# Two layers' mixtures of experts: a feed-forward tile's side work in other thirds, and expert weights loaded at another time

**Profile.** How to read it: one execution, slowest core, us unless ns; L and a number is a source line. 1 busy time by engine, 2 the same in 40 slices (tenths; PEclk the granted TensorE clock), 3 DMA queues, 4 the chain that set the end, 5 groups by cost and what they waited for, 6 DMA issues and landing times.

```text
span 621.9 us, 12912 instructions
## 1 busy us (share of the span) xinstructions
PE 481.4 (77%) x4999; PEld 313.1 (50%) x4999; DVE 394.9 (63%) x1109; ACT 273.1 (44%) x538; POOL 257.0 (41%) x312
## 2 busy tenths in 40 slices
PE   4978898993258998587886888855769999888872
PEld 1762344562137996243442434433547777666630
DVE  2676454589753673566465466666799777888712
ACT  2144556642021206526634666642634556555503
POOL 4511352232450211224447431465641577667623
PEclk9976999995597999699997999986779999999967
DMA  8990000025381002400000000000123122440141
GB/s 304 416 378 11 2 3 3 2 58 148 72 254 28 3 3 89 198 2 2 2 1 2 4 2 3 20 31 27 39 62 106 52 73 84 140 158 31 40 152 67
DMA packets 20221, 47.78 MB, mean 77 GB/s; under 512 B 5248, under 2 KB 9216, under 8 KB 19200
## 3 DMA queue, kind: packets, MB, share of 16 engines
q1 hardware_dynamic: 16576, 39.57, 19.0%
q0 software_dynamic: 3584, 7.38, 3.5%
HBM read 30.66 MB, written 16.14 MB: 75 GB/s over the span
## 4 chain that ended last, share of the span: by engine, by line
PE 52%; DVE 17%; ACT 9%; issue 8%; POOL 6%; DMA 5%; SPq 1%; POOLq 0%; ACTq 0%; DVEq 0%
PE big L821 12%; PE big L774 6%; PE one L821 5%; ACT pool L1509 5%; PE big L573 5%; PE big L554 3%; PE one L590 3%; DVE PT L1040 3%; POOL xd L1815 2%; DMA pool<-xw,few 2%; PE one L491 2%; POOL pool L1853 2%; PE big L899 1%; DMA rows<-in_rows 1%; DVE stats L930 1%
## 5 line engine op out<-in xcount | busy, mean ns | idle before, releaser
L821 PE MATMUL big<-poolr 128*128 128x512 f32 (+1 forms) x216 | 73.8, 425 | 19.5 <-issue 13.6
L1760 POOL TENSOR_SCALAR veps<-mv 128x2 f32<-128x2 f32 (+1 forms) x36 | 8.3, 230 | 179.1 <-DVE mv L933 167.6
L1033 DVE TENSOR_REDUCE mx<-big 128x16 f32<-128x1024 f32 x32 | 39.2, 1224 | 48.4 <-PE big L554 48.3
L1825 POOL DMA_INDIRECT y<-qs,few x56 | 61.8, 1103 | 17.1 <-issue 15.0
L1509 ACT ACTIVATE pool<-qs,constants 128x512 f32<-128x512 f32 x96 | 61.0, 709 | 3.0 <-DVE qs L1008 3.0
L1704 ACT ACTIVATE pool<-big 128x512 f32<-128x512 f32 (+1 forms) x54 | 32.2, 598 | 64.0 <-PE big L821 61.4
L573 PE MATMUL big<-pool 64*64 64x512 f32 x384 | 52.4, 621 | 8.8 <-ACT pool L1509 5.3
L1779 POOL TENSOR_SCALAR pool<-pool,constants 128x512 f32<-128x512 f32 x64 | 43.0, 690 | 31.5 <-PE big L554 30.9
L821 PEld LDWEIGHTS big<-poolr 128*128 128x128 f32 (+1 forms) x216 | 39.6, 192 | 31.8 <-issue 16.0
L1544 ACT ACTIVATE PT<-big 128x1024 f32<-128x1024 f32 x32 | 32.6, 1020 | 35.1 <-PE big L578 35.1
L1371 DVE TENSOR_TENSOR pool<-pool,big 128x512 f32<-128x512 f32 (+1 forms) x54 | 36.9, 682 | 16.3 <-ACT pool L1704 16.3
(11 more groups left out here) (268 smaller groups left out, 1074.8 us busy)
## 6 DMA issues: line engine op xcount, KB each, us to landing
xd<-rl SPq DMA_DIRECT2D x1, 7540.0 KB, 36.4
w<-in_w_gu SPq DMA_DIRECT2D x1, 4416.0 KB, 20.2
PT<-xd SPq DMA_DIRECT2D x14, 260.0 KB, 3.2
pool<-in_w_down SPq DMA_DIRECT2D x2, 1536.0 KB, 12.8
w<-in_w_gu SPq DMA_DIRECT2D x1, 2816.0 KB, 9.7
vbd<-in_w_gu SPq DMA_DIRECT2D x7, 352.0 KB, 3.1
vbd<-y SPq DMA_DIRECT2D x4, 512.0 KB, 5.4
vbd<-in_w_gu SPq DMA_DIRECT2D x1, 1728.0 KB, 10.5
```

The source lines that it names most:

```text
L821: last = mm(o, weights[a_], data[b_], start=start and i == 0, stop=stop and i == len(PASSES) - 1)
L1033: v.tensor_reduce(mx[:, r % 2, :], slot_of[L, "m", r][:].rearrange("p (h k) -> p h k", h=H), X, ALU.max)\
L1825: g_.indirect_dma_start(out=y2, out_offset=bass.IndirectOffsetOnAxis(ap=dest[:, k, i:i + 1], axis=0), in_=yb[k % 2][:, i, :], in_offset=No ...
```

**Old kernel.**

- time, median of 3 runs: 619.58 us (619.15 to 620.53)
- the profiled execution's own time: 623.69 us
- its span in the trace: 621.9 us
- TensorE (PE) matmuls busy: 481.4 us, 77%
- VectorE (DVE) busy: 394.9 us, 63%
- ScalarE (ACT) busy: 273.1 us, 44%
- GpSimd (POOL) busy: 257.0 us, 41%

**Reference program.**

```python
# layer 0: 64 experts, top 8 of each token, 32 places per expert
topk_p, topk_i = jax.lax.top_k(probs, TOP_K)
dispatch = dispatch.at[flat_e, pos].set(x_rep, mode='drop')
g = jax.nn.silu(jnp.einsum('ech,eih->eci', dispatch, w_gate))
u = jnp.einsum('ech,eih->eci', dispatch, w_up)
y = jnp.einsum('eci,ehi->ech', g * u, w_down)
# layer 1: a shared expert, and the top 2 of 7 routed ones
out = shared_out
for e in range(E_ROUTED):
    out = out + w[..., e:e + 1] * _expert(x, rg[e], ru[e], rd[e])
# _expert(h, g, u, d) = (silu(h @ g.T) * (h @ u.T)) @ d.T, 128 -> 352 -> 128
```

**Change tried.** In the first mixture, SyncE asks for the first half of the down weights once the cross-attention's score maxima are done, for the second part of the up weights (`moe_upb`) once the cross-attention's last values are done and the first rows are written, and for the second half of the down weights before the routing weights are written. Nothing waits for the second group of gathers any more.

In the last feed-forward, outside the first shared tiles, the next tile's tokens are turned in and split at the first third (`c == 0`) rather than the second. The weights of the next tile are split in two parts, gate and up, then down, at different thirds, with a semaphore for each. A finished tile is scaled out at the second third, copied out of PSUM at the third one, and turned back a tile later at the first. SyncE loads each later block of tokens ahead of one load of weights instead of behind it.

```diff
@@ -843,6 +843,8 @@
                 k, e = CUTS[c][1], weights_of(n)
                 if c == 0:
                     take(pe, "one", ("ffn.acc", n), "ffn.acc_sb", n + 1, at=n % 2)
+                if c == 0:
+                    pe.wait_ge(S("ffn.dn_split"), splits_for(n))
                 if low_by_pool(n, c):
                     pe.wait_ge(S("ffn.h_pool"), nth(n) + 1)
                 else:
@@ -873,11 +875,13 @@
                         w = [wgt[:, u * I1 + r0:u * I1 + r0 + k] for wgt in (whigh[e], wlowr[e][0])]
                         last = passes(o[0:k, u * 512:u * 512 + 512], w, [xs[n % 2][:, i, :] for i in range(2)], True, True)
                     last.then_inc(S("ffn.gu_psum"), 1)
-                if c == 1 and n + 1 in ROUTED_AT:
+                if c == 0 and n + 1 in ROUTED_AT:
                     turn_in(n + 1)
                 if 2 <= j:
                     down(j - 2)
-                if c == 2 and n >= 1:
+                if c == 0 and 2 <= n < NTILE:
+                    turn_back(n - 2)
+                if c == 2 and n == NTILE - 1:
                     turn_back(n - 1)
 
             def ffn():
@@ -1324,14 +1328,17 @@
                     if g >= 1:
                         start_stage(after("moe"), g - 1)
 
-            def split_low(k):
+            def split_low(k, parts=("gu", "dn")):
 
                 gu, dn = wlow[k] if k < E1 else (wraw[k % 2][:, 0:2 * I1], wraw[k % 2][:, 2 * I1:])
                 e = k if k < E1 else k - R1
                 gur, dnr = wlowr[e]
-                dve.wait_ge(S("ffn.w_high"), k + 1)
-                v.tensor_tensor(gur, gu, whigh[e][:, 0:2 * I1].bitcast(F32), ALU.subtract)
-                v.tensor_tensor(dnr, dn, whigh[e][:, 2 * I1:].bitcast(F32), ALU.subtract).then_inc(S("ffn.w_split"), 1)
+                if "gu" in parts:
+                    dve.wait_ge(S("ffn.w_high"), 2 * k + 1)
+                    v.tensor_tensor(gur, gu, whigh[e][:, 0:2 * I1].bitcast(F32), ALU.subtract).then_inc(S("ffn.w_split"), 1)
+                if "dn" in parts:
+                    dve.wait_ge(S("ffn.w_high"), 2 * k + 2)
+                    v.tensor_tensor(dnr, dn, whigh[e][:, 2 * I1:].bitcast(F32), ALU.subtract).then_inc(S("ffn.dn_split"), 1)
 
             def x_low(n):
 
@@ -1376,12 +1383,19 @@
                     v.tensor_tensor(hp[c][0:k, 1, :], h_full[c][0:k], hp[c][0:k, 0, :].bitcast(F32), ALU.subtract).then_inc(S("ffn.h_low"), 1)
                 if j == 4:
                     share_out()
-                if c == (2 if n in first_ones else 0):
+                if n in first_ones:
+                    if c == 1:
+                        x_low(n + 1)
+                    elif c == 2:
+                        for q in splits_at(n):
+                            split_low(q)
+                else:
+                    if c == 0 and n + 1 < NTILE:
+                        x_low(n + 1)
                     for q in splits_at(n):
-                        split_low(q)
-                if c == 1 and n + 1 < NTILE:
-                    x_low(n + 1)
-                if c == 0 and n - 2 in SHARED_AT:
+                        if c >= 1:
+                            split_low(q, ((), ("gu",), ("dn",))[c])
+                if c == 1 and n - 2 in SHARED_AT:
                     shared_in(n - 2)
 
             def ffn():
@@ -1632,7 +1646,7 @@
                     xT_out("moe", g)
                     start_stage(after("moe"), g)
 
-            def split_high(k):
+            def split_high(k, parts=("gu", "dn")):
 
                 if k < E1:
                     if k == 0:
@@ -1646,8 +1660,10 @@
                     act.wait_ge(S(f"ffn.raw{k % 2}"), 32 * ((k - E1) // 2 + 1))
                     act.wait_ge(S("ffn.d_psum"), 3 * (ROUTED_AT[e - 1] + 1))
                     gu, dn = wraw[k % 2][:, 0:2 * I1], wraw[k % 2][:, 2 * I1:]
-                a(whigh[e][:, 0:2 * I1], gu, ACT.Copy)
-                a(whigh[e][:, 2 * I1:], dn, ACT.Copy).then_inc(S("ffn.w_high"), 1)
+                if "gu" in parts:
+                    a(whigh[e][:, 0:2 * I1], gu, ACT.Copy).then_inc(S("ffn.w_high"), 1)
+                if "dn" in parts:
+                    a(whigh[e][:, 2 * I1:], dn, ACT.Copy).then_inc(S("ffn.w_high"), 1)
 
             def x_high(n):
 
@@ -1702,14 +1718,19 @@
                 if j >= 2:
                     act.wait_ge(S("ffn.gu_read"), j - 1)
                 a(sil[j % 2][0:k, :], slot_of["ffn.gu", j][0:k, 0:512], ACT.Silu).then_inc(S("ffn.silu"), 1)
-                if c == 0 and n - 2 in ROUTED_AT:
+                if c == (1 if n in first_ones else 0) and n + 1 < NTILE:
+                    x_high(n + 1)
+                if n in first_ones:
+                    if c == 2:
+                        for q in splits_at(n):
+                            split_high(q)
+                else:
+                    for q in splits_at(n):
+                        if c != 1:
+                            split_high(q, (("gu",), (), ("dn",))[c])
+                if c == 1 and n - 2 in ROUTED_AT:
                     y_out(n - 2)
-                if c == (2 if n in first_ones else 0):
-                    for q in splits_at(n):
-                        split_high(q)
-                if c == 1 and n + 1 < NTILE:
-                    x_high(n + 1)
-                if c == 1 and n >= 1:
+                if c == (1 if n == NTILE - 1 else 2) and n >= 1:
                     acc_out(n - 1)
 
             def ffn():
@@ -1928,15 +1949,15 @@
                     for b2 in range(2):
                         sp.dma_start(rows[b2][:, c0 * G:c1 * G, D:D + E0], wn[64 * b2:64 * b2 + 64, c0 * G:c1 * G]).then_inc(S("moe.rows"), 16)
 
-                write_rows(0, NC - 1)
+                sp.wait_ge(S("x.m_psum"), NP * XORD["x0"] + NP)
+                sp.dma_start(wd0[0:I0, 0:E0 // 2], d["w_down0"][:, 0:E0 // 2]).then_inc(S("ld_moe_down"), 16)
                 sp.wait_ge(S("attn.pv_done"), NP * ORD["x0"] + NP)
                 load("iota", iota16, d["iota16"])
+                write_rows(0, NC - 1)
+                load("moe_upb", w0b, d["w_gu0"][:, EW:])
                 write_rows(NC - 1, NC)
-                sp.dma_start(wd0[0:I0, 0:E0 // 2], d["w_down0"][:, 0:E0 // 2]).then_inc(S("ld_moe_down"), 16)
+                sp.dma_start(wd0[0:I0, E0 // 2:], d["w_down0"][:, E0 // 2:]).then_inc(S("ld_moe_down2"), 16)
                 write_weights(0, NC)
-                sp.wait_ge(S("moe.xg1"), 4 * 16)
-                load("moe_upb", w0b, d["w_gu0"][:, EW:])
-                sp.dma_start(wd0[0:I0, E0 // 2:], d["w_down0"][:, E0 // 2:]).then_inc(S("ld_moe_down2"), 16)
 
             def ffn():
                 def x_in(k, at):
@@ -1948,6 +1969,7 @@
                 def weights_in(k, e):
                     if k >= 2:
                         sp.wait_ge(S("ffn.w_split"), E1 + k - 1)
+                        sp.wait_ge(S("ffn.dn_split"), E1 + k - 1)
                     sp.dma_start(wraw[k % 2][:, 0:2 * I1], d["w_gu1"].rearrange("p e g i -> p e (g i)")[:, e, :]).then_inc(S(f"ffn.raw{k % 2}"), 16)
                     sp.dma_start(wraw[k % 2][:, 2 * I1:], d["w_down1"].rearrange("p e c h -> p e (c h)")[:, e, :]).then_inc(S(f"ffn.raw{k % 2}"), 16)
 
@@ -1962,10 +1984,11 @@
                     weights_in(k, bass.ds(experts[k], 1))
                 for e in range(2, R1):
                     x_in(e, xd_blocks[:, 4 * e, :])
-                for k in range(MORE):
+                x_in(R1, xd_blocks[:, bass.ds(blocks[0], 1), :])
+                for k in range(1, MORE):
                     x_in(R1 + k, xd_blocks[:, bass.ds(blocks[k], 1), :])
-                    if k + 2 < MORE:
-                        weights_in(k + 2, bass.ds(experts[k + 2], 1))
+                    if k + 1 < MORE:
+                        weights_in(k + 1, bass.ds(experts[k + 1], 1))
                 for k in range(2):
                     sp.wait_ge(S(f"ffn.y_scattered{k}"), 16 * G * (R1 + MORE) // 2)
                 rows = y2[0:2 * NT].rearrange("(p n r) h -> p (n r h)", n=NP, r=2)
```

**Forecast.** The prediction took idle stretches of TensorE, in the first mixture and the late feed-forward tiles, as the time to win: 619.6 - 7.8 - 7 = 604.8 us, stated as 604.5, between 599 and 611.

**After the run.** Faster: a run takes 1.3% less time than it did.

The changed kernel takes 611.88 us (median of 4 runs, 610.15 to 613.43) against 620.06 us before (4 runs, 619.15 to 621.16): a ratio of 0.9868, 95% interval 0.9836 to 0.99. That is 8.2 us faster; 604.5 was forecast, within 599 to 611.

The account below looks back on a forecast made before the run.

Parts of the forecast that it names:

- The loads: First mixture: moving both weight loads ahead of the gathers ends TensorE's 6.33 us wait and slow matmuls; 7.8 us in all.
- The feared cost: First mixture: the routing weights' write might land late behind the moved loads; 1 us was allowed for it.
- The 1 us set against it: First mixture: 1 us taken off the gain in case the routing weights' write lands late behind the loads.
- 2.5 was said: First mixture, matmuls behind the wait: 1.5 us from slow ones, perhaps another 1 us from short ones beside them.
- The feed-forward: Seven late tiles of the last feed-forward: TensorE's waits of 1.17 us shrink, some waiting stays; 7 us gained.
- The step that failed: Late feed-forward tiles: next tile's low half ahead of the split, split spread over two thirds, should end each 1.17 us wait.
- VectorE's load: Late feed-forward tiles: VectorE would stand at 94% if all 8.2 us went, so some waiting stays and 7 us is counted.
- The slower outcome: Gathers start 6 us late, seven early tiles wait 1.17 us each, late ones gain nothing: about 626 us; slower given 0.03.

**Why the prediction was right in its first half and wrong in its second.**

The change has two parts, forecast at 7.8 and 7 us, together from 619.6 to 604.5 us. It brought 8.2 us: 620.06 to 611.88. The main cause of the gain is the first part: the first mixture's weight loads no longer share the DMA engines with the gathers of its tokens. With the loads moved alone the kernel took 612.66 us, against 620.90 for the kernel before beside it. The second part, the last feed-forward's side work in other thirds, brought nothing: that stage took 196.78 us before and 196.83 after. (Two traces of the same feed-forward can differ by 2 us: with the loads moved alone it was 194.58.)

**The loads: right, the sum in part by luck.** The prediction said that TensorE's 6.33 us wait for the third group of gathered tokens would go, with some slow matmuls behind it, 7.8 us in all. The wait went, and from the first gather to the mixture's last matmul 73.68 us became 65.91, which is 7.77 us. The feared cost, that the routing weights' write would land late behind the loads, didn't show: the gathers start right behind the list of tokens, as before. The 1 us set against it was thus not needed, but another loss took its place. The work behind the wait became 2.87 us shorter (7.21 to 4.34 us, at a granted clock of 1.00 of full speed instead of 0.57), where 2.5 was said; the matmuls ahead of it became 1.46 us longer (3.31 to 4.77 us, at 0.64 instead of 1.00), behind a wait of about 3.1 us for VectorE that both kernels have. What lowered the clock there isn't shown. The gathers' landing shows why the move pays: before, the six that were issued behind the loads took a median of 10.5 us to land, and the ten issued up to then 2.6 us; now all sixteen take a median of 2.6 us. The Trainium skill, *DMA: Bandwidth & Descriptors*, § Issuing engines are not separate DMA queues, says that transfers started by different engines run on the same 16 DMA engines and interleave; the trace agrees, with 10.5 against 2.6 us.

**The feed-forward: wrong.** Each tile of 512 tokens is computed in three thirds of the hidden features. The seven late tiles need the weights of an expert chosen at run time, and VectorE makes the low half of these weights (the split) while the tile before runs. The prediction counted on 7 us from the waits of 1.17 us ahead of these tiles. The step that failed is "The change takes that half ahead of the split and spreads the split over two thirds, so the wait should go". A late tile's first third waits for two things from VectorE: the tokens' low half and the gate and up part of its weights' split. The prediction followed the one that ended last in the old trace and freed it. The other then ended last. It stands at the end of the second third's work on VectorE, in program order behind that third's product and its two halves; and the second third itself had moved back on TensorE, since turning (transposing) the next tokens in and a finished tile back (0.60 us each) now both stand ahead of it. So a loop of 8.17 us runs from a tile's first third through the second third, the activation, VectorE's product, its two halves and the split to the next tile's first third. The wait didn't go: over the late tiles it was 5.8 us, against 8.2 before. A late tile took 8.08 us on average, against 8.53 before and 7.12 where TensorE is the limit: 0.45 us won of 1.41.

What shows it: with the split moved ahead of the two halves, and nothing else, a late tile fell to 7.72 us (the kernel took 610.13 us, a difference within the spread of the runs). With VectorE's small copies of routing weights, which wait for GpSimd, moved to the second third as well, the tile fell to 7.12 us and the kernel to 604.34 us. The copies moved alone, with the split left where it was, won nothing (8.25 us a tile, 613.0 us): VectorE then idled 1.21 us, waiting for the activation.

**A cost that the prediction didn't have.** The change turns the first routed tile's tokens in a third sooner, and TensorE then stands until their load has landed (1.22 us). That tile starts 47.75 us behind the feed-forward's first matmuls instead of 45.42. With that one turning-in put back it started at 45.04 us, and the kernel took 610.5 us, within the spread of the runs. The wait is about half of the loss; the rest goes with TensorE's granted clock, which was 0.65 instead of 0.78 in the 14 us around it. What held the clock down isn't shown: with the split and the copies moved, and this turning-in left early, TensorE still waited 0.59 us there, but the clock was 0.78 and the tile started at 45.63 us. The 2.3 us lost here and the 0.4 us lost in the seventh routed tile, in which the first late weights are split, are what the seven late tiles had won (2.8 us).

**VectorE's load: a caution for the wrong reason.** The prediction held back about 1 us because VectorE would stand at 94%. In the kernel with the split and the copies both moved it does (49.89 of 53.00 us of the late tiles), and TensorE is busy 52.73 of those 53.00 us. What delayed TensorE was the order of VectorE's instructions, and a wait inside one of them.

**The slower outcome** that the prediction named, gathers that start late and early tiles that wait too, showed in no part: the gathers start as they did, and the six early routed tiles took 42.82 us before and 42.87 after.

**What to carry to other kernels.**

A wait for several things shows only the one that comes last; before counting a wait as won, find when each of the others would be ready in the new order, and add up the loop from one tile to the next that they close. What an in-order engine does for the next tile belongs ahead of what only the current one's later steps need: here one instruction moved past two others was worth 0.36 us a tile. Two limits of nearly one length hide each other, so an edit that wins nothing alone (here the small copies, moved away from GpSimd's work) can be worth 0.6 us a tile once the other is gone.

**What the runs showed of the hardware.**

A VectorE copy of 4 elements in each of 128 partitions took 0.16 us, but 0.88 to 1.89 us in 13 of the 14 routed tiles of the changed kernel (1.2 us on average over all), where GpSimd subtracted two SBUF tiles of 128x512 at the same time (1.30 us), and it ended with that subtraction to 0.04 us. Written as a sum over one element, at the same place beside the same subtraction, it took 0.15 us. The Trainium skill, *SBUF — State Buffer*, § SBUF: two separate sides, says that VectorE and GpSimd share a pair of ports under an exclusive lock, held for the whole instruction, and § Who interferes with whom of that page counts `copy` among the operations that can take it and `tensor_reduce` on trn2 among those that never do; the runs agree, with 1.2 against 0.15 us.
